# Two-expert routing: tokens sorted by their pair of experts, and the sums kept in SBUF

### Which function is being tuned?

```python
def _moe_forward(x, Wr, br, W1, b1, W2, b2):
    logits = xf @ Wr + br                      # xf: (6000, 128), 8 experts
    probs = softmax(logits)
    vals, idx = top_k(probs, 2)
    cw = (one_hot(idx, E) * vals[..., None]).sum(axis=1)
    for e in experts:                          # W1[e]: 128x512, W2[e]: 512x128
        h = relu(xf @ W1[e] + b1[e])
        out += cw[:, e, None] * (h @ W2[e] + b2[e])

h = tok(x)
h = h + attn(layernorm(h))
h = h + _moe_forward(layernorm(h), ...)
```

### What was edited?

Each token gets one row, placed by its unordered pair of experts (28 pairs), with its eight shares, its mean, its norm factor and its number beside it. After all eight batches, an index per sorted position gathers the rows into 47 tiles of 128 tokens that stay in SBUF. A table lists the 121 (tile, expert) units, at most 2 x 47 + 28 - 1; unused ones work on a spare tile of zeros. Each unit's result is multiplied by the share and added to the tile's row in SBUF; when the last unit of a tile is through, one indirect DMA writes the tile's rows to `out`. There is no early table, no zero padding in DRAM and no residual write.

```diff
-TILE = 256
-NTILES = (2 * NTOK + E * (TILE - 1)) // TILE
-EARLY = B - 2
+TILE = 128
+PAIRS = [(a, b) for a in range(E) for b in (range(a + 1, E) if a % 2 == 0 else range(E - 1, a, -1))]
+NP = len(PAIRS)
+NTILES = -(-NTOK // TILE)
+NU = 2 * NTILES + NP - 1
+GATHER0 = 8
+PERIOD = 6
+AHEAD = 2
...
# GpSimd
             def scatter(b):
...
-                for c in range(2):
-                    for j in range(NT):
-                        pool.indirect_dma_start(
-                            rows, bass.IndirectOffsetOnAxis(ap=pos[:, b % 2, c, j:j + 1], axis=0),
-                            xrow[:, b % 2, j, :], None).then_inc(sent[b % 2], 16)
+                for j in range(NT):
+                    pool.indirect_dma_start(
+                        rows, bass.IndirectOffsetOnAxis(ap=pos[:, b, j:j + 1], axis=0),
+                        row[0:TOK, NT * b + j, :], None).then_inc(sent, 16)
...
+            def gather(t):
+                pool.indirect_dma_start(
+                    row[:, t, :].bitcast(I32), None, rows.bitcast(I32), bass.IndirectOffsetOnAxis(ap=gidx[:, t:t + 1], axis=0)
+                ).then_inc(x_in[t % 8], 16)
+
+            pool.wait_ge(sent, 16 * NT * B)
+            pool.wait_ge(index_ready, 1)
+            for t in range(GATHER0):
+                gather(t)
...
+            for t in range(GATHER0, NTILES):
+                pool.wait_ge(x_in[t % 8], 16 * (t // 8))
+                gather(t)
...
-                for r in range(BLK):
-                    pool.indirect_dma_start(
-                        out_rows, bass.IndirectOffsetOnAxis(ap=dst[:, v, r:r + 1], axis=0), ysb[:, v, r, :], None,
-                        bounds_check=last, oob_is_err=False, compute_op=ALU.add).then_inc(added[u], 16)
+            for t in range(NTILES):
+                n = LAST if t == NTILES - 1 else TILE
+                finished = pool.value_load(stab[0:1, t:t + 1], min_val=2, max_val=NU)
+                pool.wait_ge(y_acc, finished)
+                pool.reg_alu(bound, finished, NTOK - 1, op=ALU.max)
+                pool.indirect_dma_start(
+                    out_rows, bass.IndirectOffsetOnAxis(ap=row[0:n, t, DEST:DEST + 1].bitcast(U32), axis=0),
+                    row[0:n, t, 0:D], None, bounds_check=bound, oob_is_err=False).then_inc(out_sent, 16)
# VectorE
+            def accumulate(u):
+                i = u % 2
+                dve.reg_load(sum_at[i], vtab[0:1, u, 0:1])
+                dve.reg_load(share_at[i], vtab[0:1, u, 1:2])
...
+                dve.wait_ge(y_ps, u + 1)
+                total = flat[:, bass.ds(at, D)]
+                dve.scalar_tensor_tensor(total, YPS[u % 2], flat[:, bass.ds(share, 1)], total, ALU.mult,
+                                         ALU.add).then_inc(y_acc, 1)
...
+            for u in range(NU):
+                if u + 2 < NU:
+                    low(u + 2)
+                accumulate(u)
+                if u % 2 == 0 and u // 2 + AHEAD + 1 < NTILES:
+                    split_low(u // 2 + AHEAD + 1)
# TensorE
+            def hidden(u, slot, tiles):
+                pe.reg_load(tile_at[slot], ptab[0:1, u, 0:1])
+                pe.reg_load(expert_at[slot], ptab[0:1, u, 1:2])
...
+                pe.wait_ge(x_sbuf, tiles)
+                if since(u, 3):
+                    pe.wait_ge(h_low, u - 2)
...
                 for f in range(FC):
+                    to = HPS[slot][:, TILE * f:TILE * f + TILE]
+                    pe.matmul(to, lhsT=chunk(w1h, f, at), rhs=x_high_part, start=True, stop=False)
+                    pe.matmul(to, lhsT=chunk(w1h, f, at), rhs=x_low_part, start=False, stop=False)
+                    last = pe.matmul(to, lhsT=chunk(w1l, f, at), rhs=x_high_part, start=False, stop=True)
...
-                    last = pe.matmul(to, lhsT=ones16[0:64, 0:128], rhs=b2h[:, bass.ds(at, D)], start=False, stop=True)
+                last = pe.matmul(to, lhsT=ones16[:, :], rhs=b2h[:, bass.ds(at, D)], start=False, stop=True)
...
-            over_tiles(pe, tile, 0, EARLY_TILES - XB)
-            pe.wait_ge(table_ready, 2)
-            over_tiles(pe, tile, EARLY_TILES - XB, NTILES - 2)
+            def with_tile(u, i, v):
+                t = half(u, i, v)
+                if v % 2 == 0:
+                    turn_x(t + AHEAD, (v // 2 + AHEAD) % 3)
+                hidden(u + 2, (v + 2) % 3, t + 2)
+                result(u, v % 3, YPS[v % 2])
...
+            for u in range(NU - 2):
+                (with_tile if u < 2 * (NTILES - AHEAD) else without_tile)(u, u // PERIOD, u % PERIOD)
```

More of the change, by code:

```diff
@@ L180, in audio_tower @@
         topi = sb("topi", [TOK, NT, E], U32)
+        ids = sb("ids", [TOK, NT, 2])
+        code = sb("code", [TOK, 2, NT])
+        oh = sb("oh", [TOK, 2, NT, E])
+        chosen = sb("chosen", [TOK, 2, NT, E])
         exl = sb("exl", [TOK, 2, NT, E])
[L182 to L192, removed]
+        mask = sb("mask", [TOK, 2, NT, NP], BF16)
+        msum = sb("msum", [TOK, B + 1, NP], BF16)
+        mrow = sb("mrow", [TOK, NP])
+        sums = sb("sums", [TOK, 2, NT])
+        rk = sb("rk", [TOK, NT, NP])
+        posf = sb("posf", [TOK, NT])
+        pos = sb("pos", [TOK, B, NT], U32)
+        row = sb("row", [128, SLOTS, ROWF])
         wraw = sb("wraw", [128, 2, WCH])
@@ L200, in audio_tower @@
         w1row = sb("w1row", [128, 2, WCH])
[L201 to L213, removed]
@@ L227, in audio_tower @@
[L227 to L234, removed]
@@ L235, in audio_tower @@
[L235 to L238, removed]
+        b2h = sb("b2h", [128, E * D], F16)
+        cnt = sb("cnt", [128, NP])
+        ends = sb("ends", [128, NP])
+        starts = sb("starts", [128, NP])
+        shift = sb("shift", [128, NP])
+        spos = sb("spos", [128, NTILES])
+        past = w1row[:, :, :].rearrange("p a n -> p (a n)")[:, 0:NTILES * NP].rearrange("p (t n) -> p t n", t=NTILES)
@@ new lines, in audio_tower @@
+        addr = sb("addr", [128, NTILES])
+        gidx = sb("gidx", [128, NTILES], U32)
+        tile_lo = sb("tile_lo", [128, 2])
+        meets = sb("meets", [128, NP])
+        used = sb("used", [128, E, NP])
+        uses = sb("uses", [128, E])
+        usesb = sb("usesb", [128, E], BF16)
+        nuses = sb("nuses", [128, 1])
+        nusesb = sb("nusesb", [128, 1], BF16)
+        order = sb("order", [128, E])
+        before = sb("before", [128, 1])
+        unit_ids = sb("unit_ids", [128, NU])
@@ new lines, in audio_tower @@
+        is_unit = sb("is_unit", [128, E, NU], BF16)
+        tile_ids = sb("tile_ids", [128, 1], BF16)
+        expert_ids = sb("expert_ids", [128, E], BF16)
+        units = sb("units", [1, 2, NU])
+        ptab = sb("ptab", [1, NU, 3], I32)
+        vtab = sb("vtab", [1, NU, 2], I32)
+        stab = sb("stab", [1, NTILES], I32)
+        xhl = sb("xhl", [128, 3, 2, D], F16)
+        xT = big[:, :, :].rearrange("p a n -> p (a n)").bitcast(F16).rearrange("p (t n) -> p t n", t=SLOTS)
+        hhi, hlo = (w[:, :].bitcast(F16)[:, 0:3 * FC * TILE].rearrange("p (u n) -> p u n", u=3) for w in (wqkv_sb, wg_sb))
@@ L269, in audio_tower @@
         zeroed = sem("zeroed")
-        zeros = sem("zeros")
-        count_ps = sem("count_ps")
-        table_ready = sem("table_ready")
-        pads_ready = sem("pads_ready")
-        count_read = sem("count_read")
-        x_in = [sem(f"x_in{i}") for i in range(XB)]
+        counts_ps = sem("counts_ps")
+        count_read = sem("count_read")
+        index_ready = sem("index_ready")
+        uses_ready = sem("uses_ready")
+        before_ps = sem("before_ps")
+        is_unit_ready = sem("is_unit_ready")
+        units_ps = sem("units_ps")
+        units_read = sem("units_read")
+        table_ready = sem("table_ready")
+        spare_ready = sem("spare_ready")
+        x_in = [sem(f"x_in{i}") for i in range(8)]
+        x_high = sem("x_high")
+        x_low = sem("x_low")
+        acc_ready = sem("acc_ready")
         x_ps = sem("x_ps")
@@ L336, in loads_before, with since, half @@
             return 2 * (k // 2 + 1)
[L338 to L354, removed]
+        def since(u, n):
+            return not isinstance(u, int) or u >= n
+        def half(u, i, v):
+            return PERIOD // 2 * i + v // 2
         block = ctx.enter_context(nc.Block())
@@ L401, in _ @@
                         sp.dma_start(raw[r:r + 1, :], b2.rearrange("(a e) f -> a (e f)", a=1)).then_inc(wload[k % 2], 16)
[L403 to L439, removed]
+            sp.wait_ge(out_sent, 16 * NTILES)
         @block.gpsimd
@@ new lines, in _ @@
+            table_const(pool.memset(contains[:, :, :], 0.0))
+            grid = contains[:, :, :].rearrange("p e n -> p (e n)")
+            for a in range(E - 1):
+                run = [p for p, pair in enumerate(PAIRS) if pair[0] == a]
+                lo, n = run[0], len(run)
+                b, up = PAIRS[lo][1], 1 if a % 2 == 0 else -1
+                table_const(pool.iota(pair_codes[:, lo:lo + n], [[up * (16 * a + 1), n]], base=a + (16 * a + 1) * b,
```

(221 more changed lines are left out.)

307 lines of the change are left out of this document (106 added, 201 removed).

### What does the profiler show before the change?

The page is one execution under the profiler, slowest core; times in us unless marked ns, Lnnn a source line. Parts: engine busy times, 40 slices in busy tenths (PEclk is TensorE's granted clock), DMA queues, the critical chain, the costliest instruction groups (busy, mean ns, idle before and its releaser), DMA issues.

```text
span 492.3 us, 10750 instructions
## 1 busy us (share of the span) xinstructions
PE 360.6 (73%) x3097; PEld 281.9 (57%) x3098; DVE 275.2 (56%) x927; ACT 184.1 (37%) x449; POOL 327.6 (67%) x251
## 2 busy tenths in 40 slices
PE   1678789798997945049988898898988897887000
PEld 0356567576775634038876677686765676675000
DVE  6767768998796675586534445444434444444000
ACT  1434456756653541124433442333433423330000
POOL 8992300388887877878757767668658666765663
PEclk9855566766566555559998998999988989998655
DMA  6301432064222223355435445445434433322110
GB/s 216 110 0 30 144 87 85 16 177 102 69 52 75 66 55 76 77 135 147 114 53 62 60 63 71 53 70 67 64 49 53 61 52 46 37 24 25 15 15 0
DMA packets 47928, 34.09 MB, mean 69 GB/s; under 512 B 11710, under 2 KB 44014, under 8 KB 47892
## 3 DMA queue, kind: packets, MB, share of 16 engines
q0 software_dynamic: 23232, 12.66, 19.3%
q1 hardware_dynamic: 24660, 20.98, 15.2%
HBM read 15.58 MB, written 18.85 MB: 70 GB/s over the span
## 4 chain that ended last, share of the span: by engine, by line
POOL 28%; DMA 24%; issue 19%; DVE 11%; PE 7%; POOLq 5%; ACT 3%; SPq 1%; DVEq 0%; ACTq 0%
DMA out<-big,dst 18%; POOL rows L513 16%; POOL out L549 12%; DMA rows<-xrow,pos 4%; POOLq L539 3%; DMA w1row<-in_L_ffn_W 1%; PE ps_qk L1161 1%; DMA temp_sb<-in_L_attn_temperature 1%; DVE topi L933 1%; PE ps_tok L1124 1%; DVE xrow L957 1%; DVE wg_sb L1054 1%; PE ps_qk L1096 1%; ACT wg_sb L703 1%; PE ps_tok L1220 1%
## 5 line engine op out<-in xcount | busy, mean ns | idle before, releaser
L549 POOL DMA_INDIRECT out<-big,dst x108 | 167.3, 1549 | 76.6 <-DMA out<-big,dst 51.0
L513 POOL DMA_INDIRECT rows<-xrow,pos x96 | 118.1, 1230 | 64.8 <-issue 63.6
L1043 DVE SCALAR_TENSOR_TENSOR mine<-big,et 128x2 f32<-128x2 f32 x108 | 19.0, 217 | 106.7 <-DMA out<-big,dst 106.7
L1298 PE MATMUL ps_sim<-w2h,wqkv_sb 128*128 x216 | 42.4, 225 | 15.5 <-DVE wg_sb L1054 15.5
L1298 PE MATMUL ps_norm<-w2h,wqkv_sb 128*128 x216 | 43.0, 225 | 12.0 <-DVE wg_sb L1054 11.8
L1300 PE MATMUL ps_norm<-w2h,wg_sb 128*128 x216 | 42.5, 222 | 0.0
L1299 PE MATMUL ps_norm<-w2l,wqkv_sb 128*128 x216 | 42.4, 222 | 0.0
L1300 PE MATMUL ps_sim<-w2h,wg_sb 128*128 x216 | 41.9, 222 | 0.0
L1299 PE MATMUL ps_sim<-w2l,wqkv_sb 128*128 x216 | 41.7, 221 | 0.0
L736 ACT ACTIVATE wqkv_sb<-ps_tok 128x1024 f16<-128x1024 f32 x27 | 27.6, 1023 | 27.5 <-PE ps_tok L1286 27.5
L1054 DVE SCALAR_TENSOR_TENSOR wg_sb<-ps_qk,wqkv_sb 128x1024 f16<-128x1024 f32 x27 | 33.1, 1224 | 8.7 <-ACT wqkv_sb L736 6.4
(11 more groups left out here) (239 smaller groups left out, 916.1 us busy)
## 6 DMA issues: line engine op xcount, KB each, us to landing
big<-rows SPq DMA_DIRECT2D x54, 133.0 KB, 2.3
out<-h SPq DMA_DIRECT2D x8, 375.0 KB
wraw<-in_L_ffn_W SPq DMA_DIRECT2D x4, 512.0 KB, 7.7
w1row<-in_L_ffn_W SPq DMA_DIRECT2D x4, 512.0 KB, 8.0
wraw<-in_L_ffn_W SPq DMA_DIRECT2D x8, 256.0 KB, 4.1
out<-big,dst POOLq DMA_INDIRECT x108
rows<-xrow,pos POOLq DMA_INDIRECT x96
rows<-zrow SPq DMA_DIRECT2D x1, 1197.0 KB
```

The lines of the kernel that those rows point to most:

```text
L513: pool.indirect_dma_start(rows, bass.IndirectOffsetOnAxis(ap=pos[:, b % 2, c, j:j + 1], axis=0), xrow[:, b % 2, j, :], None).then_inc(sent ...
L549: pool.indirect_dma_start(out_rows, bass.IndirectOffsetOnAxis(ap=dst[:, v, r:r + 1], axis=0), ysb[:, v, r, :], None, bounds_check=last, oo ...
L1043: ins = dve.scalar_tensor_tensor(mine[:, u, r], tail[:, r, 0:2], et[:, bass.ds(t, 1)], tail[:, r, 2:4], ALU.is_equal, ALU.mult)
L1298: pe.matmul(to, lhsT=hi, rhs=chunk(w2h, f, at * FC), start=(f == 0), stop=False)
```

### How fast was the old version?

| | us |
|---|---|
| median of 3 runs | 498.4 (492.49 to 500.93) |
| profiled execution, its own time | 493.98 |
| its span | 492.3 |
| TensorE matmul busy | 360.6 |
| VectorE busy | 275.2 |
| ScalarE busy | 184.1 |
| GpSimd busy | 327.6 |

### Faster or slower?

Run time went up by 30.3%.

The kernel became slower: 644.67 us median (640.07 to 649.59, 4 runs) against 496.15 us (492.49 to 500.93, 4 runs), a ratio of 1.303 with a 95% interval of 1.285 to 1.321. The profiled execution took 648.35 us with a span of 646.2 us.

A forecast was written before the change was run, and what follows sets the result against it. The prediction took the expert phase, paced by TensorE's matmuls, as what remains: start 218 us, plus 121 units of 1.7 us (206 us), plus a tail of 4 us, gives 428 us, range 397 to 465.

The forecast's parts named there:

- the expert phase would still start at about 218 us: Start of the expert phase: sooner front part and waiting for all batches roughly cancel, so it stays about 218 us.
- The front part: Before the expert phase: halved row scatters and fewer wide VectorE copies should end it some 15 us sooner.
- the tail behind TensorE would go: After TensorE's end: removing GpSimd's 108 scatter-adds cuts a tail of about 37 us to 4, so 33 us go.
- VectorE would not be the limit: Expert phase: VectorE's low part, sum and split need about 1.1 us a unit, not the limit.
- with handovers and some lower clock I take 1.7 us: Expert phase: about 1.45 us a unit unstalled, raised to 1.7 us; 121 units give 206 us.
- two matmuls that start 0.05 us apart: TensorE in the expert phase: unstalled 128-column matmuls start 0.055 us apart, so about 1.45 us a unit.
- The strongest way to the other side: Expert phase: register loads or program fetch raise a unit to 2.3 us, giving 500 us; chance of slower 0.07.

### Why was the prediction wrong?

The forecast was 428 us, a start of the expert phase at 218 us, 121 units of 1.7 us and a tail of 4 us; the kernel took 644.67 us. The main cause: TensorE's own instruction stream became the limit. Each of the 121 units of 128 tokens carries two table look-ups of 0.30 us and 20 address operations of 29 to 46 ns, and these stand in line with the matmuls. With all of them replaced by constants, so that TensorE no longer followed the routing, the kernel took 421.24 us; the whole slowdown, and more, hangs on them. How the 223.4 us are shared out depends on what is taken away first. Without the look-ups alone the kernel took 552.28 us, 92.4 us less, and the address operations are the remaining 131.0 us. With the look-ups kept and 15 of the 20 address operations taken away it took 473.8 us, 170.9 us less, and only 52.6 us remain for the look-ups and the last five. In either order the address operations are the larger part.

Point by point:

- That the expert phase would still start at about 218 us was right: 217 us. The front part did run ahead, as forecast: the last batch's choice of experts came 18 us sooner (211.3 us before, 193.2 us after, by the start of its last index search), and the wait for all batches, the scatter and the first gather used it up again.
- That the tail behind TensorE would go was right in kind; sized at 4 us, it is 8.9 us, for 38.3 us before.
- That VectorE would not be the limit, with 1.1 us of work a unit, was right: busy 135.89 us of 415 us, 1.1 us a unit, and two look-ups of 0.30 us of its own besides. In the run with constant addresses on TensorE these stayed, and a unit took 1.62 us.
- The step that failed is "with handovers and some lower clock I take 1.7 us". The pace was read from two matmuls that start 0.05 us apart, and the unit was built from it, as if a matmul's columns set TensorE's pace wherever no other engine is waited for; the register operations were put at nothing. Such a pace holds only where the instruction stream runs ahead. The unit took 3.47 us. With constant addresses it took 1.62 us, and start, phase and tail were 213.5, 195.9 and 9.8 us for the forecast's 218, 206 and 4: the terms were nearly right for a kernel whose addresses cost nothing.
- The strongest way to the other side was stated as register loads before each unit's sum, or the fetch of the written-out program, with 2.3 us a unit. The loads that mattered were TensorE's, and the larger part was address arithmetic, which was not named; even that way gave 500 us only. Written out or in a loop is not the point: the kernel before, in its loop, also needed 0.24 us for three matmuls when TensorE came out of a wait.

Why did the kernel before suffer less? It had the same kinds of operations, but a tile had 256 rows: one look-up a tile, 54 in all, not two a unit, 242 in all; first-layer matmuls of 256 columns, 0.11 us apart, that leave more time to prepare the next; and 13 second-layer matmuls and 4 transposes without a register operation before the next look-up, about 17 x 0.056 = 0.95 us of queued work. In its trace they cover the look-up: in 43 of 53 tiles the first matmul behind the transposes starts 0.056 us after the last of them. A unit of 128 rows has half the work of such a tile and two look-ups in place of one, and this cover is gone.

How little 128 columns hide can be estimated from the trace. Three matmuls with their two address operations repeat every 0.237 us in the changed kernel (median), while TensorE works 0.168 us on them (with constant addresses). The two operations last 46 and 32 ns, and 58 ns pass from the end of a look-up to the next operation, with no matmul between. If the same holds behind each operation, the two take 0.194 us, more than the matmuls. By this estimate the 22 operations of a unit come to 2.66 us, by their lengths alone to 1.38 us; a unit lost 1.85 us against constant addresses, so that some of them run beside matmuls. How much of each does was not isolated.

The Trainium skill's page "Perfetto Trace Analysis", section "Sequencer Loop", says that an engine's sequencer pushes engine instructions into a queue and starts control instructions itself, as it reads them. It does not say that register operations are control instructions; if they are, the trace agrees: with the look-ups moved 13 matmuls ahead of their use the kernel took 647.44 us, and the pause of about a microsecond stood at the look-ups' new place.

### What carries over to other kernels?

Before making tiles smaller, count the register operations a unit of work puts into the busiest engine's own program, and lay their time beside the matmuls': a pace read from back-to-back matmuls holds only where queued work without register operations lies ahead of each look-up and each address. Look at the matmuls just behind a wait: there the profile shows the pace of the instruction stream itself. Moving a look-up earlier in the same stream did not hide it here; more matmuls for each address, as in the kernel before, or addresses that are constants did.

### What did the hardware show that was not expected?

- A look-up of one number from SBUF into a TensorE register took 300 ns (median of 121), on VectorE 302 and 309 ns. The Trainium skill's page "Runtime: NRT & Kernel Launch", section "Instruction fetch mechanics", gives about 200 ns for a register load. That section does not speak of loads from SBUF, for which the measured number stands.
- Taking away register operations changed the pace of TensorE at a granted clock near full: 0.24 us for three matmuls at a clock of 0.99 without look-ups, 0.168 us at 0.99 with constants. The clock was not what slowed the changed kernel.
- An offset computed for a matmul's address took 46 ns, a second one from the same register 32 ns: more than half of the 0.056 us of a 128-column matmul.
